# Expert outputs weighted and scatter-added into the residual from the expert stage of a four-block transformer kernel, in place of gathering them in later stages

### What is the reference?

```python
def _L0_ffn_ref(x, expert_embeddings, first_linear, second_linear):
    ...
    n_tokens = batch * seq
    expert_capacity = math.ceil(n_tokens / E * CAP_FACTOR)
    weights = _router(x, expert_embeddings)
    ones = (weights > 0).astype(weights.dtype)
    cap_ones = jnp.where(jnp.cumsum(ones, axis=0) <= expert_capacity, ones, 0.0)
    caw = weights * cap_ones
    vals, idx = jax.lax.top_k(caw.T, expert_capacity)
    index = idx.reshape(-1)
    x_flat = x.reshape(n_tokens, hidden)
    tokens = x_flat[index].reshape(E, expert_capacity, hidden)
    inter = jax.nn.relu(jnp.einsum('ech,eih->eci', tokens, first_linear))
    out = jnp.einsum('eci,ehi->ech', inter, second_linear)
    out = out * vals[:, :, None]
    final = jnp.zeros((n_tokens, hidden), x.dtype).at[index].add(out.reshape(-1, hidden))
    return final.reshape(x.shape)
...
x = x + _L0_attn_a_ref(_layernorm(x, axis=-1), ...)
x = x + _L0_ffn_ref(_layernorm(x, axis=-1), ...)
x = x + _L0_attn_b_ref(_layernorm(x, axis=-1), ...)
x = x + _L0_ffn_ref(_layernorm(x, axis=-1), ...)
```

### What was edited?

The queue rows get four more elements, so that they are 260 wide: the two weights of the token, its number plus one, and the slot of its first pick. The attention stages write these into `z` before they scatter it. In the expert stage VectorE derives from them, for each chunk, the row numbers and the weights of the 512 queue rows (`places`); ScalarE and VectorE multiply with the weights as they move the product out of PSUM; and GpSimd adds the 512 rows of 1 KB into the residual in DRAM with four indirect DMAs that accumulate (`compute_op=ALU.add`). Before an expert's first scatter it waits until all scatters of the expert before have landed. The first expert stage also writes zeros over the queue rows that it has read; rows with no token go to 128 spare rows behind the residual. `done`, the tables, the gathers of the ALiBi stage with their additions and its store of the sum, and the combine stage are gone; the ALiBi stage writes its result straight into `out`.

```diff
@@ -45,6 +45,9 @@
 EPS = 1e-5
 BIG = 65536.0
 STACK = 6 * HD
+META = 4
+ROW = C + META
+ROWS_OUT = NB * T + P
 
 
 class Turns:
...
@@ -236,18 +239,10 @@
         link(V.tensor_scalar(kept[:], r[:], 1.0, None, ALU.is_ge))
         link(V.scalar_tensor_tensor(kept[:], r[:], float(CAP), kept[:], ALU.is_le, ALU.mult))
         link(V.tensor_scalar(r[:], kept[:], -BIG, BIG, ALU.mult, ALU.add))
-        V.tensor_tensor(tab["w"][:, bass.ds(i * TOPK * TT, TOPK * TT)].rearrange("p (k t) -> p k t", t=TT),
-                        p[:], kept[:], ALU.mult)
+        V.tensor_copy(z[:, :, C:C + TOPK].rearrange("p t k -> p k t"), p[:])
+        V.tensor_scalar(z[:, :, C + 2], z[:, :, C + 2], float(T), None, ALU.add)
+        V.tensor_tensor(z[:, :, C + 3], s[:, 0, :], r[:, 0, :], ALU.add)
         V.tensor_tensor(b["idx"][:].rearrange("p (k t) -> p k t", t=TT), s[:], r[:], ALU.add).then_inc(S["idx_ready"], 1)
...
+    issue_rows(nc, pool, z, b, d, S, i)
     pool.wait_ge(S["sent"], 16 * TOPK * TT * (i + 1))
 
 
-def issue_rows(nc, pool, z, b, d, S, i, tab):
+def issue_rows(nc, pool, z, b, d, S, i):
     pool.wait_ge(S["idx_ready"], i + 1)
     apart(pool, S["pool_passed"])
-    nc.gpsimd.tensor_copy(tab["idx"][:, bass.ds(i * TOPK * TT, TOPK * TT)], b["idx"][:])
     for n in range(TOPK * TT):
         pool.indirect_dma_start(d["queue"], bass.IndirectOffsetOnAxis(ap=b["idx"][:, n:n + 1], axis=0),
                                 z[:, n % TT, :], None, bounds_check=NE * CAP - 1, oob_is_err=False).then_inc(S["sent"], 16)
...
@@ -610,7 +605,7 @@
                 pool.wait_ge(S["h2_ready"], i)
                 V.tensor_tensor(res[:], res[:], y[:], ALU.add).then_inc(S["res_ready"], 1)
             if "C" in on_now:
-                send_rows(nc, pool, z, b, d, S, i - 2, tab)
+                send_rows(nc, pool, z, b, d, S, i - 2)
             if isinstance(i, int) and i == 1:
                 pool.wait_ge(S["cleared"], CLEARED)
 
...
@@ -805,9 +800,10 @@
                     if u == AT["logit"] + 4:
                         route_weights(nc, dve, chain_c.link, b, S, i - 2)
                     if AT["cum"] <= u < AT["cum"] + 3:
-                        route_ranks(nc, dve, chain_c.link, b, w, JM, bank, full, free, n, S, i - 2, tab, u - AT["cum"])
+                        route_ranks(nc, dve, chain_c.link, b, w, JM, bank, full, free, n, S, z, u - AT["cum"])
             if isinstance(i, int) and i == 1:
                 dve.wait_ge(S["cleared"], CLEARED)
+                V.tensor_copy(z[:, :, C + 2], ids[:])
 
         periods(dve, period)
 
...
@@ -989,13 +985,18 @@
 
     bank, full, free = banks(nc, ctx, used, prefix)
     ident = sb("ident", [P, P])
-    x = [sb(f"x{p}", [P, TT, C]) for p in range(2)]
+    x = [sb(f"x{p}", [P, TT, ROW]) for p in range(2)]
+    slots, spare, nought = sb("slots", [P, TT]), sb("spare", [P, TT]), sb("nought", [P, ROW])
+    first, second, won, got = (sb(n, [P, TT]) for n in ("first", "second", "won", "got"))
+    wt = [sb(f"wt{p}", [P, TT]) for p in range(2)]
+    idx = [sb(f"idx{p}", [P, TT], U32) for p in range(2)]
     whole = {"w1": sb("w1", [P, CT, EI]), "w2": sb("w2", [P, IT, C])}
     w1 = [sb(f"w1p{p}", [P, 2, CT, EI], F32R) for p in range(2)]
     w2 = [sb(f"w2p{p}", [P, 2, IT, C], F32R) for p in range(2)]
     xT, h = sb("xT", [P, 2, CT, T], F32R), sb("h", [P, 2, IT, T], F32R)
     y = [sb(f"y{p}", [P, TT, C]) for p in range(2)]
-    S = sems(nc, used, prefix, "ident x_in0 x_in1 w_in w_hi w_lo x_hi h_hi y_out0 y_out1 sp_passed pe_passed")
+    S = sems(nc, used, prefix, "ident consts x_in0 x_in1 w_in w_hi w_lo x_hi h_hi y_out0 y_out1 wt_ready own noughts cleared "
...
@@ -1026,15 +1029,22 @@
         def load_rows(n, p):
             sp.dma_start(x[p][:], rows(d["queue"], n)).then_inc(x_in[p], 16)
 
-        def transposed(n):
+        def taken(n):
+
             for c in range(CT):
                 sp.wait_ge(full[J.bank(("xT", c))], J.turn(n, ("xT", c)))
                 apart(sp, S["sp_passed"])
+            sp.wait_ge(S["wt_ready"], n + 1)
+            apart(sp, S["sp_passed"])
+            if empties:
+                sp.dma_start(rows(d["queue"], n), nought[:].unsqueeze(1).broadcast_to([P, TT, ROW])).then_inc(S["cleared"], 16)
 
         load_rows(0, 0)
         load_weights(0)
         load_rows(1, 1)
-        transposed(0)
+        if empties:
+            sp.wait_ge(S["noughts"], 1)
+        taken(0)
         load_rows(2, 0)
 
         def chunk(n, j, q):
@@ -1044,17 +1054,35 @@
                     sp.wait_ge(S["w_lo"], 2 * e)
                     apart(sp, S["sp_passed"])
                     load_weights(e)
+            if exists(n + 1):
+                taken(n + 1)
             if exists(n + 3):
-                transposed(n + 1)
                 load_rows(n + 3, (q + 1) % 2)
+
+        chunks(sp, chunk)
+        if empties:
+            sp.wait_ge(S["cleared"], 16 * CHUNKS)
+
+    @block.gpsimd
+    def _(pool):
+        V = nc.gpsimd
+        V.memset(nought[:], 0.0).then_inc(S["noughts"], 1)
+        def chunk(n, j, q):
+
             for k in range(2):
-                sp.wait_ge(free[J.bank(("o", k))], J.drained(n, ("o", k)))
-                apart(sp, S["sp_passed"])
-            sp.dma_start(rows(d["done"], n), y[q % 2][:]).then_inc(y_out[q % 2], 16)
-
-        chunks(sp, chunk)
+                pool.wait_ge(free[J.bank(("o", k))], J.drained(n, ("o", k)))
+                apart(pool, S["pool_passed"])
+            if q % chunks_of == 0:
+                for p in range(2):
+                    after(pool, y_out[p], 16 * TT * (chunks_of * j + q // 2))
+                    apart(pool, S["pool_passed"])
+            for t in range(TT):
+                pool.indirect_dma_start(target, bass.IndirectOffsetOnAxis(ap=idx[q % 2][:, t:t + 1], axis=0), y[q % 2][:, t, :],
+                                        None, compute_op=ALU.add).then_inc(y_out[q % 2], 16)
+
+        chunks(pool, chunk)
         for p in range(2):
-            sp.wait_ge(y_out[p], 16 * (CHUNKS // 2))
+            pool.wait_ge(y_out[p], 16 * TT * (CHUNKS // 2))
 
     def cut_high(act, e, at, k):
         name, dst = (("w1", w1), ("w2", w2))[k]
...
@@ -1086,9 +1114,12 @@
             if exists(n + 1):
                 rows_high(n + 1)
             k = J.bank(("o", 0))
-            after(act, y_out[q % 2], 16 * (chunks_of * j + q // 2))
+            after(act, y_out[q % 2], 16 * TT * (chunks_of * j + q // 2))
+            act.wait_ge(S["wt_ready"], n + 1)
             act.wait_ge(full[k], J.turn(n, ("o", 0)))
-            nc.scalar.activation(y[q % 2][:, 0:2, :], bank[k][:].rearrange("p (t c) -> p t c", t=2), ACT.Copy).then_inc(free[k], 1)
+            for t in range(2):
+                ins = nc.scalar.activation(y[q % 2][:, t, :], bank[k][:, t * C:(t + 1) * C], ACT.Copy, scale=wt[q % 2][:, t:t + 1])
+            ins.then_inc(free[k], 1)
             e, at = weights_next(j, q)
             if q % chunks_of in (1, 2) and (not isinstance(e, int) or e < NE):
 
...
@@ -1099,6 +1130,26 @@
     @block.vector
     def _(dve):
         V = nc.vector
+        chain = Chain(S["own"], dve, 5, S["dve_passed"])
+        dve.wait_ge(S["consts"], 32)
+
+        def places(n, p, arrived):
+
+            chain.start(n)
+            dve.wait_ge(x_in[p], arrived)
+            apart(dve, S["dve_passed"])
+            after(dve, y_out[p], TT * (arrived - 16))
+            apart(dve, S["dve_passed"])
+            w0, w1, ident_of, slot0 = (x[p][:, :, C + k] for k in range(META))
+            chain.link(V.tensor_scalar(slots[:], slots[:], float(T), None, ALU.add))
+            V.scalar_tensor_tensor(got[:], ident_of, 0.0, spare[:], ALU.is_equal, ALU.mult)
+            chain.link(V.tensor_tensor(won[:], slot0, slots[:], ALU.is_equal))
+            V.scalar_tensor_tensor(idx[p][:], ident_of, -1.0, got[:], ALU.add, ALU.add)
+            chain.link(V.tensor_tensor(first[:], won[:], w0, ALU.mult))
+            chain.link(V.scalar_tensor_tensor(second[:], won[:], 0.0, w1, ALU.is_equal, ALU.mult))
+            chain.link(V.tensor_tensor(wt[p][:], first[:], second[:], ALU.add))
+            chain.end()
+            dve.sem_inc(S["wt_ready"], 1)
 
         def rows_low(n):
             for c in range(CT):
...
@@ -1119,9 +1171,13 @@
             if exists(n + 1):
                 rows_low(n + 1)
             k = J.bank(("o", 1))
-            after(dve, y_out[q % 2], 16 * (chunks_of * j + q // 2))
+            after(dve, y_out[q % 2], 16 * TT * (chunks_of * j + q // 2))
+            dve.wait_ge(S["wt_ready"], n + 1)
             dve.wait_ge(full[k], J.turn(n, ("o", 1)))
-            V.tensor_copy(y[q % 2][:, 2:4, :], bank[k][:].rearrange("p (t c) -> p t c", t=2)).then_inc(free[k], 1)
+            V.tensor_tensor(y[q % 2][:, 2:4, :], bank[k][:].rearrange("p (t c) -> p t c", t=2),
+                            wt[q % 2][:, 2:4].unsqueeze(2).broadcast_to([P, 2, C]), ALU.mult).then_inc(free[k], 1)
+            if exists(n + 1):
```

(176 more changed lines are left out.)

41 lines of the change are left out of this document (16 added, 25 removed).

### Where does the old version spend its time?

How to read it: one execution, slowest core, us unless ns; L and a number is a source line. 1 busy time by engine, 2 the same in 40 slices (tenths; PEclk the granted TensorE clock), 3 DMA queues, 4 the chain that set the end, 5 groups by cost and what they waited for, 6 DMA issues and landing times. The chain is left out here.

```text
span 7131.2 us, 115403 instructions
## 1 busy us (share of the span) xinstructions
PE 6174.5 (87%) x35584; PEld 3967.6 (56%) x35584; DVE 3817.0 (54%) x9501; ACT 2761.3 (39%) x5281; POOL 1796.7 (25%) x1874
## 2 busy tenths in 40 slices
PE   4999999999999999889589999999999999969700
PEld 3666666666666666578445454555554545458600
DVE  3444444444444444333377777777777777533323
ACT  1333333333333333233135555555555555623200
POOL 1122222212222222200222322333323223110076
PEclk7999999999999999899789999999999999979955
DMA  8544444444444443023365555555445545223252
GB/s 205 105 102 102 102 99 102 100 100 98 92 91 89 89 89 64 21 98 103 88 113 113 114 113 111 113 109 103 96 89 93 92 88 93 49 71 104 87 171 90
DMA packets 534691, 704.18 MB, mean 99 GB/s; under 512 B 72436, under 2 KB 347776, under 8 KB 534086
## 3 DMA queue, kind: packets, MB, share of 16 engines
q1 hardware_dynamic: 484768, 628.54, 42.4%
q0 software_dynamic: 49344, 68.10, 3.7%
HBM read 425.62 MB, written 335.54 MB: 107 GB/s over the span
## 5 line engine op out<-in xcount | busy, mean ns | idle before, releaser
L1490 DVE TENSOR_REDUCE b_nm<-b_bank 128x1 f32<-128x512 f32 x2048 | 1295.0, 682 | 366.3 <-PE b_bank L1661 342.3
L1421 ACT ACTIVATE b_pr<-b_bank 128x512 f32<-128x512 f32 x2048 | 1108.1, 594 | 787.9 <-PE b_bank L1648 774.1
L729 DVE TENSOR_REDUCE l_nm<-l_bank 128x2 f32<-128x384 f32 x1024 | 542.1, 552 | 970.8 <-PE l_bank L864 912.2
L1661 PE MATMUL b_bank<-b_KS,b_QS 102*128 102x512 f32 x2048 | 790.7, 454 | 118.8 <-DVE b_nm L1490 89.7
L1648 PE MATMUL b_bank<-b_QS,b_KS 103*128 103x512 f32 x2048 | 856.4, 484 | 39.3 <-issue 26.6
L640 ACT ACTIVATE l_pr<-l_bank 128x384 f32<-128x384 f32 (+2 forms) x1280 | 531.2, 424 | 632.5 <-PE l_bank L837 623.0
L1661 PEld LDWEIGHTS b_bank<-b_KS,b_QS 102*128 102x128 f32 x2048 | 366.8, 194 | 727.8 <-issue 443.9
L1575 PE MATMUL b_bank<-b_pr,b_VP 128*32 128x512 f32 x4096 | 569.5, 629 | 0.2 <-ACT b_oT L1409 0.2
L1648 PEld LDWEIGHTS b_bank<-b_QS,b_KS 103*128 103x128 f32 x2048 | 376.6, 196 | 259.8 <-ACT b_pr L1421 138.1
L837 PE MATMUL l_bank<-l_QS,l_KS 97*128 97x384 f32 (+2 forms) x1280 | 520.6, 414 | 0.0
L941 PE MATMUL l_bank<-l_nT,l_w 128*128 128x512 f32 x1024 | 490.6, 602 | 18.2 <-issue 10.9
(11 more groups left out here) (226 smaller groups left out, 9133.1 us busy)
## 6 DMA issues: line engine op xcount, KB each, us to landing
l_QS<-d_q_parts SPq DMA_DIRECT2D x384, 128.0 KB
l_KS<-d_k_parts SPq DMA_DIRECT2D x384, 128.0 KB
b_QS<-d_q_parts SPq DMA_DIRECT2D x384, 128.0 KB, 7.0
b_KS<-d_k_parts SPq DMA_DIRECT2D x384, 128.0 KB, 7.4
d_q_parts<-l_parts SPq DMA_DIRECT2D x64, 512.0 KB, 2.8
d_k_parts<-l_parts SPq DMA_DIRECT2D x64, 512.0 KB, 2.8
e_x<-d_queue SPq DMA_DIRECT2D x64, 512.0 KB, 3.8
d_done<-e_y SPq DMA_DIRECT2D x64, 512.0 KB, 2.9
```

The source lines that it names most:

```text
L729: V.tensor_reduce(nm[:, t, 2 * hp:2 * hp + 2], bank[at][:, 0:2 * QW].rearrange("p (h k) -> p h k", h=2), AX.X, ALU.max, negate=True).then_ ...
L1421: A.activation(pr[:, slot % 2, 2 * (u % 2) + s, :], bank[k][:], ACT.Exp).then_inc(free[k], 1)
L1490: V.tensor_reduce(nm[:, t, h:h + 1], bank[at][:], AX.X, ALU.max, negate=True).then_inc(free[at], 1)
L1661: M.matmul(bank[at][:], QS[1 - p][0:ROWS, h, t * P:(t + 1) * P], KS[1 - p][0:ROWS, h // 2, :], start=True, stop=True).then_inc(full[at], 1)
```

### What were the times without the change?

| | before |
|---|---|
| time, median of 3 runs | 7132.45 us |
| profiled execution, span | 7131.2 us |
| busy: TensorE, VectorE, ScalarE, GpSimd | 87%, 54%, 39%, 25% |
| MB moved by the DMA queues | 704.18 |

### Did it help?

| | before | after |
|---|---|---|
| time, median of 4 runs | 7134.41 us (7129.93 to 7143.86) | 6674.35 us (6657.67 to 6692.96) |
| profiled execution: time, span | 7136.38, 7131.2 us | 6668.44, 6666.5 us |
| busy: TensorE, VectorE, ScalarE, GpSimd | 87%, 54%, 39%, 25% | 92%, 55%, 42%, 25% |
| MB moved by the DMA queues | 704.18 | 638.12 |

A forecast was written before the change was run, and what follows sets the result against it. It took TensorE to pace the expert and second attention stages, and GpSimd's gathers the combine stage. Its terms, 7132 - 383 - 40 - 11 + 10, gave 6708 us; it predicted 6700 us, range 6630 to 6820.

The forecast's parts named there:

- the combine stage is gone: End of the kernel: about 390 us paced by 256 gathers disappears, four scatters follow instead; net -383 us.
- the new tail: After the last expert chunk: four scatters, 4 x 1.03 + 2.8 = about 7 us.
- The expert stages: Scatters and small VectorE operations fit under TensorE; 0.15 us a chunk allowed, +10 us for 64 chunks.
- The strongest case against: Expert stages: adding scatters of 8 us, one after another, make a chunk 32 us, total 7920 us; slower 0.07.
- The ALiBi stage: Second attention stage: VectorE loses eight additions a batch; a third to half of TensorE's 90 us wait returns, -40 us.
- The start of the ALiBi stage: The second attention stage no longer starts with a gather, 8 x 1.03 + 2.8 = 11 us: -11 us.
- the 6708 us of the sum: Whole kernel: 7132 - 383 - 40 - 11 + 10 = 6708 us.

### Why was the prediction right, and where it was not?

The time fell from 7134.41 to 6674.35 us, by 460 us, ratio 0.9351. **The main cause is that the combine stage is gone.** Taken out of the kernel before alone, it made the time fall from 7142.7 to 6755.95 us, by 387 us. In its place stand four scatters after the last expert chunk: from VectorE's last move out of PSUM to the end it is 13.2 us instead of 389.1 us. The prediction put this at -383 us; it is -376 us. The step was right, and its term was 7 us too large, because it gave the new tail 7 us instead of 13. It priced an adding scatter like a gather, 1.03 us of GpSimd's issue, where it costs 1.54 us with 0.30 us between two (7.1 us for four instead of 4.1); the rest is 1.5 us from the last move's start to the first scatter and 4.7 us from the last issue to the end, for which it had 2.8.

**The expert stages take the work at no cost.** The prediction allowed 10 us for 64 chunks; the two stages take 405.3 and 405.1 us from first to last result, as before (405.3 and 405.4). Four scatters occupy GpSimd for 7.1 us of a chunk of 13.1 us, on an engine that had nothing else to do there, and VectorE's seven small operations of 0.16 us each per chunk fit into its idle time.

**The strongest case against, that adding scatters run one after another for as long as they take to land, is refuted.** In the kernel after four landings of 4.4 us, one after another, would already need 17.6 us of a chunk that takes 13.1. With every scatter issued a second time into a spare tensor the two stages grew by 183 us together, which is what eight issues of 1.85 us in a chunk and a wait at each change of expert make; a chunk would have needed 35 us, and the time been near 8090 us instead of 6891 us. Landing took longer than for the gathers of the old combine stage (4.4 against 2.8 us), but it overlaps. Here GpSimd's issue time is what the design had to budget, 7.1 of 13.1 us. The Trainium skill, "DMA: Bandwidth & Descriptors", section "SWDGE vs HWDGE vs iDMA", says that accumulating in a DMA is open to GpSimd alone; no run here tried another engine.

**The ALiBi stage gained 85 us, and the prediction said 40 and for the wrong reason.** This is the step that failed. It took the gain for VectorE's: eight additions of 0.48 us per batch that no longer delay the row maxima, of which a third to a half of TensorE's 90 us of waiting would come back. Put back alone into the kernel after, those additions lengthened the stage by 10 us, which is within what two measurements of one kernel differ by; VectorE had over 380 us of 2300 in which it waited for TensorE, and they went into that. The eight gathers, put back alone, cost 58 us, and not by their work: they stood ahead of the bias addition in GpSimd's order, and VectorE, which must have that sum, stood 4.3 us a batch waiting, with maxima due behind it in its own order. With the bias addition moved ahead of the gathers and nothing else changed, the kernel before fell from 7133.93 to 7070.77 us, and the stage from 2620 to 2551 us, 69 us where the change gained 85. The wait was there to be read in the trace of before, as 111 us of VectorE waiting for GpSimd's `b_res`; the prediction read only the row of TensorE's own wait for VectorE and took VectorE for busy when it was blocked.

**The size was missed for a second reason: a row of waits holds only part of what a stop costs.** TensorE's wait for the maxima shrank from 89.7 to 51.3 us over the kernel, 38 us, while the stage shrank by 85. In one batch of before, TensorE stood 2.60 us, its granted clock then fell from 1.00 to 0.50 (2.4 to 1.2 GHz), and eight projection matmuls took 3.37 us instead of 1.89: the slow ones count as busy. Over the stage, with 11827 matmuls in each trace, TensorE's idle time fell from 156.7 to 108.1 us and its busy time from 2463.8 to 2427.1 us: of the 85 us, 49 were idle time and 37 busy time made longer. The move of the bias addition alone took off 40 us of idle and 30 us of busy time, the gathers put back alone brought 31 and 27, and the additions put back alone 10 and 0. The idle part follows the edits; the busy part is less certain, because with the adding scatters doubled this unedited stage was busy 2472.7 us without such stops, at a granted clock of 0.95 instead of 0.97, for a reason that stays open.

**The start of the ALiBi stage** no longer waits for a gather: -11 us forecast, -10.4 us measured.

**Not forecast and not explained:** the profiled execution of after came 9.8 us later to its first expert results. In three profiles with the old local stage this point lies at 3074.5, 3082.0 and 3087.7 us, in five with the new one at 3080.9 to 3093.4 us. The two ranges overlap, so a small cost of the new columns is neither shown nor excluded. Of the ALiBi stage's 85 us, 10 are left with additions and gathers both put back (75 us), and 17 when their effects alone (10 and 58) are added up; the store of the sum and VectorE's wait for the gathers to land, which none of the kernels with them put back has, were not tried alone, and 10 us is no more than one kernel's runs differ by.

The time came within 34 us of the 6708 us of the sum because the combine stage is nine tenths of it. The other misses partly cancelled, which is luck: 45 us that the ALiBi stage gained beyond its term and 10 us that the expert stages did not need made the time shorter than the sum, 10 us before the first expert results and 7 us at the end made it longer. The measured terms, in the order of the kernel, are +10, 0, -10, -85, -3, 0 and -376, and the profiled span fell by 465 us.

### What carries over to other kernels?

Before you price an operation by its engine's busy time, look whether that engine waits in front of it and for whom: taking VectorE's eight additions (3.8 us) out of a batch was worth 0.3 to 0.5 us (10 us over 32 batches without the gathers, 17 us with them), and moving one operation in GpSimd's order 2.2 us (69 us over 32 batches). Where an engine's trace shows its instructions one after another in the program's order, as GpSimd's does here, put the short operation that another engine needs ahead of a row of indirect DMAs that nobody needs yet. A stage that is paced by one side engine (here by 256 gathers, 1.42 us from one to the next on average) is worth moving under a stage in which that engine is idle, as long as its issue time per unit, here 7.1 us, stays under the pace of that stage, here 13.1 us; with twice the scatters, 14.8 us, it paced the stage itself.

### What did the runs show of the hardware?

- An indirect DMA of 128 rows of 1 KB that adds occupies GpSimd for 1.54 to 1.55 us, a plain scatter of 128 rows of 1040 bytes 0.99 us. From the start of one to the start of the next it is 1.85 and 1.28 us. Besides the adding, the two differ in the row's width, the destination and the bounds check that only the plain one has, and no run takes the extra 0.55 us apart.
- From issue to landing the adding scatters took 5.4 us in the first expert stage and 3.9 us in the second (medians), and 3.8 us when twice as many were issued. Plain scatters of the kernel before took 7.6 us in its local stage and 2.4 us in its ALiBi stage, so this time differs from stage to stage for one kind of scatter, and no run shows what the adding adds to it.
- In the batch shown TensorE's granted clock fell to 0.50 behind a stop of only 2.60 us, and the eight matmuls that met it took 1.5 us longer.
- The four runs of the kernel after lie between 6657.67 us at a mean granted clock of 0.965 and 6692.96 us at 0.959, a higher clock with the shorter time in all four; seven runs of the kernel before, beside the bias addition moved, lie between 7120.8 and 7150.61 us.
